# Loading x as float32 through the SyncE queue and casting it on VectorE, with a loop step of one tile instead of two

## The edit

The load of x becomes a plain float32 copy into a new buffer `XF` (two pair slots), issued from SyncE's queue once VectorE has cast the second tile of the pair that lay there. VectorE casts each tile from `XF` to its slot of `XB`. The loop's step is one tile instead of two: transposes of tile t, matmuls of tile t-2, the K^T V product of tile t-4, with waits per tile. The order of the tiles, the matmuls and their sizes stay as they were. On VectorE the order is: cast of t, copy of K/V of t-2, cast of t+1.

```diff
+    XF = EA(nc.sbuf_tensor("XF", [128, 4 * E], F32))
...
-    for pp_i in range(NPAIR + 3):
...
-            if pp_i >= 2:
-                w('g', 't', xtp[pp_i - 2])
-            em('g', lambda g, ta=ta, r4=r4: g.dma_start(
-                out=XB[:, r4 * E:(r4 + 2) * E].rearrange("p (a f) -> p a f", a=2),
-                in_=x[ta * 128:(ta + 2) * 128, :].rearrange(
-                    "(a p) f -> p a f", p=128)).then_inc(SGP[rp2] if False else SGP[r4 // 2 + 0], 16))
-            xb_dma[pp_i] = inc(f'g{rp2}', 16)
-            w('t', f'g{rp2}', xb_dma[pp_i])
-            if pp_i >= 1:
-                w('t', 's', xte[pp_i - 1])
...
+    for t_i in range(NT + 4):
+        if t_i < NT:
+            r4 = t_i % 4
+            r2 = t_i % 2
+            if t_i % 2 == 0:
+                pr = (t_i // 2) % 2
+                if t_i >= 4:
+                    w('y', 'v', conv[t_i - 3])
+                em('y', lambda s_, t_i=t_i, pr=pr: s_.dma_start(
+                    out=XF[:, pr * 2048:(pr + 1) * 2048].rearrange(
+                        "p (a f) -> p a f", a=2),
+                    in_=x[t_i * 128:(t_i + 2) * 128, :].rearrange(
+                        "(a p) f -> p a f", p=128)).then_inc(SYL[pr], 16))
+                xb_dma[t_i // 2] = inc(f'y{pr}', 16)
+            pr = (t_i // 2) % 2
+            w('v', f'y{pr}', xb_dma[t_i // 2])
+            if t_i >= 4:
+                w('v', 't', xtp[t_i - 4])
+            em('v', lambda v, t_i=t_i, r4=r4, pr=pr: v.tensor_copy(
+                XB[:, r4 * E:(r4 + 1) * E],
+                XF[:, pr * 2048 + (t_i % 2) * E: pr * 2048 + (t_i % 2 + 1) * E]
+            ).then_inc(SV, 1))
+            conv[t_i] = inc('v')
+            w('t', 'v', conv[t_i])
+            if t_i >= 2:
+                w('t', 's', xte[t_i - 2])
+            for c in range(EC):
+                em('t', lambda t, r2=r2, r4=r4, c=c: fi(t.transpose(
+                    PT[r2][:, c * 128:(c + 1) * 128],
+                    XB[:, r4 * E + c * 128: r4 * E + (c + 1) * 128], IDB[:]),
+                    c == EC - 1))
+            xtp[t_i] = inc('t')
+            w('s', 't', xtp[t_i])
+            if t_i >= 4:
+                w('s', 't', kvq[t_i - 4])
+            em('s', lambda s, r2=r2, r4=r4: s.copy(
+                XT[:, r4 * E:(r4 + 1) * E], PT[r2][:, 0:1024]).then_inc(SS, 1))
+            xte[t_i] = inc('s')
+        tj = t_i - 2
+        if 0 <= tj < NT:
...
+            w('t', 's', xte[tj])
+            if tj >= 4:
+                w('t', 'v', kve[tj - 4])
+            for c in range(EC):
+                em('t', lambda t, rj=rj, c=c, W_=W_: fi(t.matmul(
+                    KVQP[rj][:, 0:W_],
...
+            kvq[tj] = inc('t')
+            w('v', 't', kvq[tj])
+            if tj >= 4:
+                w('v', 't', emm[tj - 4])
+            own_ = tj < OT
+            em('v', lambda v, rj=rj, W_=W_, own_=own_: fi(v.tensor_copy(
+                KVB[:, rj * 192: rj * 192 + W_], KVQP[rj][:, 0:W_]),
+                not own_, SV))
...
+            kve[tj] = inc('v')
+        tk = t_i - 4
+        if 0 <= tk < NT:
...
+            w('t', 'v', kve[tk])
...
```

More of the change, by code:

```diff
@@ L228, in build @@
     xtp = {}; xte = {}; kvq = {}; kve = {}; emm = {}
-    xb_dma = {}
+    xb_dma = {}; conv = {}
     KVQP = [PP[0][:, 0:192], PP[0][:, 512:704],
             PP[1][:, 0:192], PP[1][:, 512:704]]
-    NPAIR = NT // 2
-    for pp_i in range(NPAIR + 3):
[L234 to L237, removed]
-            if pp_i >= 2:
-                w('g', 't', xtp[pp_i - 2])
-            em('g', lambda g, ta=ta, r4=r4: g.dma_start(
-                out=XB[:, r4 * E:(r4 + 2) * E].rearrange("p (a f) -> p a f", a=2),
-                in_=x[ta * 128:(ta + 2) * 128, :].rearrange(
-                    "(a p) f -> p a f", p=128)).then_inc(SGP[rp2] if False else SGP[r4 // 2 + 0], 16))
-            xb_dma[pp_i] = inc(f'g{rp2}', 16)
-            w('t', f'g{rp2}', xb_dma[pp_i])
-            if pp_i >= 1:
-                w('t', 's', xte[pp_i - 1])
[L248 to L305, removed]
@@ new lines, in build @@
+    for t_i in range(NT + 4):
[38 more added lines that the diff above has]
+        if 0 <= tj < NT:
+            rj = tj % 4
+            W_ = 192 if tj < OT else 128
+            w('t', 's', xte[tj])
[4 more added lines that the diff above has]
+                    KVQP[rj][:, 0:W_],
+                    XT[:, rj * E + c * 128: rj * E + (c + 1) * 128],
+                    KVQT[:, c * 192: c * 192 + W_],
+                    start=(c == 0), stop=(c == EC - 1)), c == EC - 1))
+            kvq[tj] = inc('t')
[6 more added lines that the diff above has]
+                not own_, SV))
+            if own_:
+                em('v', lambda v, tj=tj, rj=rj: fi(v.tensor_copy(
+                    QN[:, tj * D:(tj + 1) * D], KVQP[rj][:, 128:192]), True, SV))
+            kve[tj] = inc('v')
+        tk = t_i - 4
+        if 0 <= tk < NT:
+            rk = tk % 4
+            w('t', 'v', kve[tk])
+            em('t', lambda t, rk=rk, tk=tk: t.matmul(
+                PEn[:], KVB[:, rk * 192: rk * 192 + 64],
+                KVB[:, rk * 192 + 64: rk * 192 + 128],
+                start=(tk == 0), stop=(tk == NT - 1)).then_inc(ST, 1))
+            emm[tk] = inc('t')
```

## What the kernel has to compute

```python
# layer 0: linear attention without softmax, then layer norm, then a gated FFN, then layer norm
Q = x @ wq.T; K = x @ wk.T; V = x @ wv.T            # x [16384, 1024], D = 64
energy  = einsum('bnd,bne->bde', K, V)              # [64, 64], a sum over all 16384 tokens
context = (Q @ energy) * sqrt(3.0 / D)
x = layernorm(x + context @ wo.T)
h = silu((x @ w1.T) * s1) * ((x @ w2.T) * s2)       # [16384, 4096]
h = gelu((h @ h1.T) * sh1)
h = gelu((h @ h2.T) * sh2)
x = layernorm(x + (h @ w3.T) * s3)
```

## Baseline

| what | value |
|---|---|
| device time, median of 3 (lowest to highest) | 3438.09 us (3429.14 to 3440.11) |
| the profiled execution: its time | 3439.17 us |
| its span on the slowest core | 3437.6 us (cores: 3419.7 to 3437.6) |
| PE busy in the span | 2847.9 us (83%) |
| ACT busy | 828.1 us (24%) |
| DVE busy | 230.9 us (7%) |
| POOL busy | 217.6 us (6%) |
| first and last start of the loop's transposes (L250) | 27.2 and 300.9 us |
| DMA busy share, 20 to 100 us | 0.82 |

### Its profile

How to read it: one execution, slowest core, us unless ns; L and a number is a source line. 1 busy time by engine, 2 the same in 40 slices (tenths; PEclk the granted TensorE clock), 3 DMA queues, 4 the chain that set the end, 5 groups by cost and what they waited for, 6 DMA issues and landing times.

```text
span 3437.6 us, 40065 instructions; the slowest of 8 cores (3419.7 to 3437.6 us)
## 1 busy us (share of the span) xinstructions
PE 2847.9 (83%) x16601; PEld 1451.9 (42%) x16601; DVE 230.9 (7%) x513; ACT 828.1 (24%) x950; POOL 217.6 (6%) x396
## 2 busy tenths in 40 slices
PE   4654388889999989999998927999999999999990
PEld 4553144444444444444444413444444444444440
DVE  1111211100000000000000022220000000000002
ACT  3443233322222222222222223330000000000002
POOL 2110011100000000000000000000000000000000
PEclk9886599999999999999999958999999999999995
DMA  6774355545565555565555532322222222222112
GB/s 101 117 122 92 104 111 111 110 93 123 123 123 123 123 117 120 121 122 122 121 122 114 117 102 101 105 97 77 83 74 74 74 74 74 74 85 74 63 66 92
DMA packets 88143, 347.12 MB, mean 101 GB/s; under 512 B 9880, under 2 KB 9952, under 8 KB 69536
## 3 DMA queue, kind: packets, MB, share of 16 engines
q0 software_dynamic: 63776, 218.72, 33.8%
q10 hardware_dynamic: 14976, 92.28, 6.5%
q1 hardware_dynamic: 9216, 33.56, 2.8%
HBM read 361.83 MB, written 109.05 MB: 137 GB/s over the span
## 4 chain that ended last, share of the span: by engine, by line
PE 75%; ACT 6%; DMA 4%; issue 3%; DVE 3%; SPq 0%; ACTq 0%; DVEq 0%; POOL 0%; POOLq 0%
PE PA L611 29%; PE PB L611 29%; PE PT L573 4%; PE PA L514 3%; PE PA L522 3%; PE PB L522 3%; PE PB L514 3%; ACT WTB L586 2%; DMA X1R<-x 2%; ACT WTB L481 1%; DMA X1R<-x1s 1%; ACT TS L346 1%; DVE X1F L407 1%; DVE X1F L375 1%; DVE X1F L674 1%
## 5 line engine op out<-in xcount | busy, mean ns | idle before, releaser
L611 PE MATMUL PA<-HB,WTB 128*128 128x512 bf16 x2560 | 571.9, 382 | 41.8 <-ACT WTB L586 27.3
L611 PE MATMUL PB<-HB,WTB 128*128 128x512 bf16 x2560 | 567.2, 380 | 30.6 <-ACT WTB L586 30.6
L611 PE MATMUL PA<-GB,WTB 128*128 128x512 bf16 x2048 | 455.7, 381 | 29.5 <-ACT WTB L586 22.5
L611 PE MATMUL PB<-GB,WTB 128*128 128x512 bf16 x2048 | 452.4, 379 | 23.7 <-ACT WTB L586 23.7
L586 ACT COPY WTB<-PT 128x1024 bf16<-128x1024 bf16 x288 | 284.1, 1015 | 491.5 <-PE PT L573 491.5
L611 PEld LDWEIGHTS PA<-HB,WTB 128*128 128x128 bf16 x2560 | 248.6, 98 | 338.4 <-issue 54.4
L611 PEld LDWEIGHTS PB<-HB,WTB 128*128 128x128 bf16 x2560 | 248.0, 98 | 322.5 <-issue 35.8
L611 PEld LDWEIGHTS PA<-GB,WTB 128*128 128x128 bf16 x2048 | 198.7, 98 | 265.0 <-issue 37.0
L611 PEld LDWEIGHTS PB<-GB,WTB 128*128 128x128 bf16 x2048 | 197.7, 98 | 256.5 <-issue 26.0
L514 PE MATMUL PA<-X1T,WTB 128*128 128x512 bf16 x512 | 124.2, 386 | 73.9 <-ACT WTB L481 50.6
L573 PE MATMUL PT<-IDB,WSB 128*128 128x128 bf16 x2304 | 166.3, 221 | 22.4 <-DMA WSB<-h 14.9
(11 more groups left out here) (117 smaller groups left out, 1384.2 us busy)
## 6 DMA issues: line engine op xcount, KB each, us to landing
WSB<-h POOLq DMA_DIRECT2D x128, 512.0 KB, 6.0
XB<-x POOLq DMA_DIRECT2D x64, 512.0 KB, 6.5
h1t<-WTB ACTq DMA_DIRECT2D x32, 1024.0 KB, 8.4
h2t<-WTB ACTq DMA_DIRECT2D x32, 1024.0 KB, 8.5
WTB<-h1t POOLq DMA_DIRECT2D x32, 1024.0 KB, 5.1
WTB<-h2t POOLq DMA_DIRECT2D x32, 1024.0 KB, 5.1
WSB<-w POOLq DMA_DIRECT2D x64, 256.0 KB, 5.3
wt<-WTB ACTq DMA_DIRECT2D x32, 512.0 KB, 6.0
```

The lines of the kernel that those rows point to most:

```text
L611: first=first, last=last, src_buf=src_buf: fi(t.matmul(PP[rp][:, g_i * 512:(g_i + 1) * 512], WTB[:, so * H + b * 1024 + j * 128: so * H + ...
```

## Measured

The kernel now needs 4.3% more time.

| what | before | after |
|---|---|---|
| device time, median of 10 runs each | 3437.99 us | 3585.5 us |
| ratio after / before, 95% interval | | 1.0433 (1.0421 to 1.0445) |
| span of the slowest core in the profiled execution | 3437.6 us | 3579.2 us |
| first transpose of the loop to the first instruction behind it | 27.2 to 305.8, 278.6 us | 27.6 to 445.0, 417.4 us |
| from there to the end of the span | 3131.8 us | 3134.2 us |

The change made the kernel 4.3% slower, and the loop alone holds it: 417.4 - 278.6 = 138.8 us of the 141.6 us by which the two spans differ. (Some executions of every kernel here, the one before included, run with one or both dies at a lower clock; the ratios and the times given for the experiments leave them out, the two medians above do not.)

What follows compares the result with a forecast made beforehand. The prediction took a serial chain between VectorE and TensorE to bound the loop: 2.46 us a tile, 315 us, plus a few load waits; 276 us go, about 318 come, +42 us, so 3480 us, 8 in 10 between 3448 and 3530.

Steps and rivals of the forecast that it cites:

- the load nearly ceases to bind: Loop over 128 tiles: a load gets some 6.5 us to land, about what it takes now, so few waits.
- the kernel gets slower: Whole kernel: 276 us go, about 318 come, +42 us, to 3480 us; slower given 0.84.
- few waits on top: Loop: waits for the load added to 315 us, about 318 in all.
- 6.5 us and two slots give little less than 4.31 us a pair: Loop before the change: 6.5 us landing time and two pair slots nearly explain the measured 4.31 us a pair.
- closed chain: Loop, each tile: cast, transposes, matmuls, K/V copy, next cast run serially; 2.26 us with slack, 289 us at full clock.
- The terms of the sum: One tile at full clock: cast 0.69, hand-over 0.14, half of 0.89, half of 1.06, hand-over 0.17, copy 0.25: 2.23 us.
- hand-overs: Between VectorE and TensorE in each tile: about 0.14 us after the cast, 0.17 us before the copy.
- the share of the lower clock: Loop: three tiles in ten at the lower clock, making 2.46 us a tile and 315 us in all.
- The length of a tile at the lower level: Loop: 2.9 us a tile when TensorE runs at its lower clock.
- The other side: Loop: load lands much sooner than 6.5 us, full clock, shorter hand-overs: 2.05 us a tile, 3424 us; faster by over 0.3%: 0.07.

## Afterwards

### Why the change made the kernel slower, and where the prediction failed

The change let VectorE cast x to bf16 and made the loop step one tile instead of two. The main cause of the loss: VectorE's in-order stream was given the cast of tile t and then the K/V copy of tile t-2, so no cast could run ahead. The next cast waits for that copy, the copy for matmuls, the matmuls stand behind the transposes of tile t, and these wait for its cast. The loop of 128 tiles grew from 278.6 to 417.4 us, which is all but 3 us of the loss. With the cast emitted one tile ahead of the copy, and loads, casts, waits and step left as they are, the kernel took about 3422 us instead of 3585.5, less than before the change (ratio 0.9951, 0.9931 to 0.9970). That the order of two instructions was the cause is therefore shown.

- The prediction said that the load nearly ceases to bind, and that the kernel gets slower; both were right. A load of 1 MB landed in 4.9 us against the 6.5 us of the converting one, and VectorE waited for it once after the start. The "few waits on top" that the prediction allowed for the load were 1.3 us. Its remark that 6.5 us and two slots give little less than 4.31 us a pair left out how long a slot is held: with the 1.85 us that passed on average from the first use of a slot to the next issue, it is (6.5 + 1.85) / 2 = 4.2 us.
- The closed chain was right: cast, transposes, matmuls, copy, cast. At full pace it was put at 2.26 us a tile and 289 us; with 8 more matmuls a tile, whose result nobody reads and which kept TensorE fast, most tiles measured 2.37 us and the loop 317 us. The terms of the sum were 2.23 us; the hand-overs were 0.20 longer (0.94 us from a cast's start to the transposes, put at 0.83; 0.79 us from the matmuls' start to the copy, put at 0.70) and the copy 0.05 shorter. Of the 28 us that the loop took over 289, about 8 lie in the 16 owned tiles (2.75 us each), whose Q columns and Q copy the sum left out, and most of the others in the mean of 2.43 us for the rest.
- The step that failed is the share of the lower clock. The prediction took three tiles in ten at it, from the mean of 0.85 in the loop before, and so 315 us; before, 32 of 128 tiles had run slow (their median transpose over 290 ns). Now all 128 tiles did, on all eight cores; with the cast ahead of the copy only 28 did. In the loop of the change the transposes have a median of 311 ns, where before it was 219. The mean of a loop with another pattern of idle time was carried over, although the change halved what TensorE runs between two waits (17 matmuls instead of 34) and put 1.1 us of idle in every 3.2 us. Filling part of that idle with those 8 matmuls a tile took the loop from 417 to 317 us. So of the 139 us that the loop lost, about 38 are the chain at full pace (less the waits for the load that are gone) and about 100 the clock, which did not rise while the idle time was there. The Trainium skill, page "TensorE: Matmul & The Clock Gate", section "Part 1: The HAM clock gate", says that the throttled state is the default and activity releases it; by that rule a loop that begins slow can stay slow, and the trace agrees: its first transposes took 1.87 us for 16, and they never got faster. Beginning slow is not enough, though. The loop before began with 1.86 us for 16, then TensorE worked from 31.22 to 35.65 us without a pause, and the next transposes were fast:

```profile
31.22 1.87 PE L250 MATMUL PT<-IDB,XB 128*128 128x128 bf16 x16 [2.16 <-ACT XT L260]
32.88 2.77 PE L273 MATMUL PA<-KVQT,XT 128*128 128x192 bf16 x16
35.65 0.55 PE L250 MATMUL PT<-IDB,XB 128*128 128x128 bf16 x7
```

- The length of a tile at the lower level was also mis-sized: 2.9 us was predicted, while its own terms sum to 3.03 us (cast 0.69, hand-over 0.14, half of 1.66, half of 1.91, hand-over 0.17, copy 0.25) and the trace shows 3.18 us, and 3.74 us in an owned tile.
- The other side that the prediction named (a quick load, full clock and shorter hand-overs, 2.05 us a tile and 3424 us) had the load right, and the clock and the hand-overs wrong; the chain alone, at full clock, already ended at 3482 us.
- The prediction did not price the finer step. Alone, with the converting load kept, it costs 23 us of loop (302 against 278.6 us; the kernel 1.0081, 1.0058 to 1.0104), since a pair's slot is freed only behind matmuls of another tile: 3.02 us on average from its first use to the next load's issue, against 1.85. The plain load and the casts in the pair step cost 70 us (3508.7 us against 3438.9). These two do not add up to the 147 us of both together. The clock is where they meet: of 128 tiles 32 were slow before, 65 with the finer step alone, 68 with the casts alone, and all 128 with both. That the shorter busy runs keep the clock down is a likely reading but not shown, since no run varied their length alone; the filler matmuls lengthened the runs and shortened the idle time at once.

### What to carry to other kernels

When work moves onto an in-order engine that also drains another engine's results, write down that engine's order and follow each wait one step further: if "produce for t+1" stands behind "drain t-k", and that drain stands behind work that needs "produce t", the loop is serial, however many buffers there are. Emit the producer a step ahead. And do not price TensorE in such a chain at the mean clock of the loop that it replaces: here the closed chain of single tiles ran at the lower clock throughout, and that of pairs for 68 of 128 tiles, where the old loop had 32. Work out the time at the lower clock too, and put it inside the range.

### What the runs showed of the hardware

- More work was faster. 1008 matmuls into an unread bank brought the loop from 417 to 317 us, since the matmuls behind 8 transposes then started 0.44 us after these had started instead of 0.81.
- The granted-clock column can read 1.00 over a stretch that runs at the lower clock. In the kernel after it reads 1.00 from 27 to 445 us on all eight cores, with transposes of 311 ns; behind the loop, from 480 to 540 us, it reads 0.50 on cores 0 and 1 and 1.00 on cores 2 to 5, whose matmuls take the same time (3.95 us for the 20 from 480 to 500 us). The Trainium skill, page "TensorE: Matmul & The Clock Gate", section "Seeing it yourself", warns that events of the clock in a trace have been seen to be unreliable; here the trace agrees, and durations settle it.
- The plain 1 MB load landed in 4.9 us with the loop at 158 to 168 GB/s and in 6.1 us at 263 GB/s, so one landing time is not a constant of the load; what made the difference was not tested.
